# Transposing the last third of a graph's attention values behind the next graph's first bilinear scores

**Profiler page.** How to read it: one execution, slowest core, us unless ns; L and a number is a source line. 1 busy time by engine, 2 the same in 40 slices (tenths; PEclk the granted TensorE clock), 3 DMA queues, 4 the chain that set the end, 5 groups by cost and what they waited for, 6 DMA issues and landing times.

```text
span 1845.7 us, 47276 instructions
## 1 busy us (share of the span) xinstructions
PE 1771.3 (96%) x14016; PEld 1659.1 (90%) x14016; DVE 1414.3 (77%) x4397; ACT 1049.6 (57%) x3052; POOL 520.4 (28%) x710
## 2 busy tenths in 40 slices
PE   5999999999999999999999999999999999999985
PEld 5999999999999999999999999999999999999973
DVE  4778778778778778778778778778778778777773
ACT  3366655566655566655566655566655566655554
POOL 2222223232223232223232223232223232223212
PEclk8999999999999999999999999999999999999986
DMA  4223232223232223232223222223222223222212
GB/s 141 74 62 89 74 82 60 67 69 88 74 82 59 68 70 88 74 81 60 68 70 88 74 80 60 68 71 88 74 76 63 68 71 88 74 75 63 68 47 67
DMA packets 132124, 136.75 MB, mean 74 GB/s; under 512 B 21632, under 2 KB 119680, under 8 KB 132096
## 3 DMA queue, kind: packets, MB, share of 16 engines
q1 hardware_dynamic: 132096, 136.41, 27.7%
HBM read 48.24 MB, written 12.58 MB: 33 GB/s over the span
## 4 chain that ended last, share of the span: by engine, by line
PE 91%; DVE 4%; ACT 2%; issue 1%; SPq 1%; DMA 1%; POOL 0%; POOLq 0%; DVEq 0%; ACTq 0%
PE psum L333 22%; PE psum L335 21%; PE psum L334 21%; PE psum L362 8%; PE psum L378 5%; PE psum L434 5%; PE psum L506 4%; PE psum L387 1%; PE psum L463 1%; PE psum L474 1%; DVE lin_lo_sb L854 1%; ACT lin_hi_sb L632 1%; ACT pvt_sb L611 1%; DMA scores_sb<-w_gnn 0%; SPq L275 0%
## 5 line engine op out<-in xcount | busy, mean ns | idle before, releaser
L690 ACT ACTIVATE probs_sb<-scores_sb,neg_max_sb 128x256 f32<-128x256 f32 x768 | 381.3, 499 | 92.5 <-DVE neg_max_sb L1022 92.3
L1022 DVE CUSTOM_DVE_ANT_0 scores_sb<-psum,amask_sb 128x256 f32<-128x256 f32 x768 | 291.5, 420 | 124.3 <-PE psum L506 119.3
L333 PE MATMUL psum<-act_hi_sb,w_hi_sb 128*128 128x256 f32 x1152 | 338.8, 294 | 9.6 <-DVE w_lo_sb L822 8.1
L335 PE MATMUL psum<-act_hi_sb,w_lo_sb 128*128 128x256 f32 x1152 | 327.7, 284 | 0.0
L334 PE MATMUL psum<-act_lo_sb,w_hi_sb 128*128 128x256 f32 x1152 | 327.7, 284 | 0.0
L333 PEld LDWEIGHTS psum<-act_hi_sb,w_hi_sb 128*128 128x128 f32 x1152 | 222.6, 193 | 22.8 <-issue 22.8
L605 ACT ACTIVATE probs_t_sb<-psum 128x512 f32<-128x512 f32 x320 | 186.0, 591 | 90.2 <-PE psum L362 81.2
L362 PE MATMUL psum<-ident_sb,probs_sb 128*128 128x128 f32 x1536 | 231.2, 277 | 3.7 <-ACT probs_sb L690 2.2
L334 PEld LDWEIGHTS psum<-act_lo_sb,w_hi_sb 128*128 128x128 f32 x1152 | 222.8, 193 | 0.0
L335 PEld LDWEIGHTS psum<-act_hi_sb,w_lo_sb 128*128 128x128 f32 x1152 | 222.4, 193 | 0.0
L362 PEld LDWEIGHTS psum<-ident_sb,probs_sb 128*128 128x128 f32 x1536 | 180.5, 142 | 13.3 <-ACT probs_sb L690 9.1
(11 more groups left out here) (107 smaller groups left out, 4602.7 us busy)
## 6 DMA issues: line engine op xcount, KB each, us to landing
qk_stack_sb<-qk_sb SPq DMA_DIRECT2D x1152, 64.0 KB, 2.0
xt_raw_sb<-xt SPq DMA_DIRECT2D x32, 384.0 KB, 3.2
x_rows_sb<-x SPq DMA_DIRECT2D x32, 384.0 KB, 3.1
out<-o_sb SPq DMA_DIRECT2D x32, 384.0 KB, 2.5
adj_rows_sb<-adj SPq DMA_DIRECT2D x32, 256.0 KB, 2.7
adjt_rows_sb<-adjt SPq DMA_DIRECT2D x32, 256.0 KB, 2.7
scores_sb<-w_gnn SPq DMA_DIRECT2D x3, 576.0 KB, 4.1
probs_sb<-w_gnn SPq DMA_DIRECT2D x3, 576.0 KB, 6.8
```

The costliest lines, as they stand in the source:

```text
L333: nc.tensor.matmul(dst, a_hi, b_hi, start=first, stop=False)
L335: return nc.tensor.matmul(dst, a_lo, b_hi, start=False, stop=last)
L690: last = nc.scalar.activation(probs[:, k % 3, i, :], scores[:, k % 3, i, :], ACT.Exp, bias=neg_max[:, k, i:i + 1], scale=-1.0, accum_out=p ...
L1022: last = nc.vector.tensor_tensor_reduce(out=scores[:, h % 3, i, :], in0=ring("qk", h)[:, i * S:(i + 1) * S], in1=amask[:, i, :], scale=-1. ...
```

**Starting point.**

| | before |
|---|---|
| median of 3 runs (lowest to highest) | 1847.32 us (1844.68 to 1849.12) |
| span of the profiled execution | 1845.7 us |
| TensorE matmul, busy | 1771.3 us (96%) |
| VectorE, busy | 1414.3 us (77%) |
| ScalarE, busy | 1049.6 us (57%) |
| GpSimd, busy | 520.4 us (28%) |
| mean granted TensorE clock | 0.983 |

**Reference program.**

```python
# first block, for each of two layers
m_left, m_right = h @ W_left.T, h @ W_right.T
u_left, u_right = h @ m_left.T / temper, h @ m_right.T / temper
u = u_left * (upper triangle and diagonal of adj) + u_right * adj_tri.T
e = exp(u) * adj
h = relu(layer_norm(e / sum(e) @ (h @ W_lin.T + b_lin)))
...
x1 = layernorm(x + h)
# second block, 12 heads of 32 features
q, k, v = x1 @ Wq + bq, x1 @ Wk + bk, x1 @ Wv + bv
scores = where(adj > 0, q @ k.T / sqrt(32) + beta * adj, -9e15)
out = layernorm(x1 + softmax(scores) @ v)
```

**Change tried.** On TensorE, `transpose_values(2, t - 1)` goes behind `bilinear(0, 0)`. On ScalarE, `exponential(0, 0)` goes ahead of the first two copies of the transposed x1. On VectorE, `project(0, 3)` goes ahead of `read_values(2, t - 1)`, and `mask_scores(0, 0)` ahead of `normalise_x1`. Nothing is computed in another way.

```diff
@@ TensorE
                 if older:
                     head_values(2, t - 1)
+                bilinear(0, 0)
                 if older:
                     transpose_values(2, t - 1)
-                bilinear(0, 0)
                 bilinear(0, 1)
                 transpose_x1(0)
@@ ScalarE
                 if older:
                     copy_values(2, t - 1)
+                exponential(0, 0)
                 x1_transposed(0)
                 x1_transposed(1)
-                exponential(0, 0)
                 x1_transposed(2)
@@ VectorE
                 project(0, 2)
+                project(0, 3)
                 if older:
                     read_values(2, t - 1)
-                project(0, 3)
+                mask_scores(0, 0)
                 normalise_x1()
-                mask_scores(0, 0)
                 mask_scores(0, 1)
```

**Estimate beforehand.** TensorE was taken to bound the kernel. A new wait of 0.8 us less 0.23 us returned leaves some 0.6 us in each of 30 graphs, 18 us in all: 1866 us, range 1853 to 1876.

**Effect.** New time over old: 1.009, so slower.

The changed kernel takes 1863.06 us (median; 1860.41 to 1865.86) against 1846.04 us before (four runs of each; the page before has three of them): ratio 1.009, 95% interval 1.0075 to 1.0104. That is 17.0 us, or 0.57 us if it is shared out over the 30 bodies with both an older and a next graph.

A forecast was written before the change was run, and what follows sets the result against it.

The forecast's parts named there:

- The prize that wasn't won: TensorE's 0.50 us idle behind the last third's value matmuls, 15 us over 30 bodies, would mostly become a wait for m_lo.
- Two terms that cancelled: On TensorE, 0.29 us of transposes and the first bilinear half only change places; the second half starts at 904.97 as before.
- The size of the new wait: The chain behind the transposes, laid end to end, puts x1's transposes on TensorE at about 907.5 instead of 906.72: 0.8 us.
- What is returned: TensorE's 0.23 us wait for the second half's masking is returned, so the projection behind starts some 0.6 us later.
- The sum: Over the graphs, 30 times 0.6 us is 18 us more, 1866 us in all.
- The step that holds only beside the late transposes: VectorE's earlier masking of the first half fits into GpSimd's 0.96 us, from the scaled read's end to the next step.

**Why the prediction was right, and which of its terms were off.**

- **The main cause.** In the changed kernel the last third of the older graph's attention values is transposed behind a whole bilinear half (the scores of one half of the rows): 3.50 us behind the start of the matmuls that sum these values, instead of 1.58 us. Behind these transposes hang VectorE's scaled read, GpSimd's addition, and the normalisation of x1, which overwrites what the addition reads. At the end of this chain TensorE waits for x1 before it can transpose it: 23.2 us in total against 3.6 us before. With the link taken away (the old third of x1 kept aside and x1 normalised ahead of the scaled read and of VectorE's masking of the first half's scores, nothing of TensorE's order undone) the changed kernel took 1846.8 us instead of 1863.06, while the same edit moved the kernel before by 2.4 us only. With the transposes alone put back in front of the first half, 11.6 of the 17.0 us went. So the loss is shown to come from this wait for x1, most of it through the place of the transposes.
- **The prize that wasn't won.** The prediction said that the 0.50 us of idle time behind those matmuls would only change its name, from ScalarE's copy of the values to m_lo, the low parts of the projections that VectorE makes and the first bilinear half needs. It did: TensorE idles 0.58 us for m_lo, 16.2 us in 28 bodies, where the wait for the copy fell by 14.7 us. With m_lo computed ahead of the layer norm's statistics this wait went, and the changed kernel took 1845.69 us, 17.4 us less: it lay on the path in full.
- **Two terms that cancelled.** The prediction let the transposes and the first half change places without gain or loss, so that the second half starts as before. It starts 0.07 us earlier (3.64 us behind the start of the value matmuls, 3.71 us before): the transposes, taken at 0.29 us, cost 0.14 us between the halves, and m_lo comes 0.08 us later than the copy did. That the two nearly cancel was luck. It also shows that in this body the cut through the bilinear matmuls costs TensorE no time of its own.
- **The size of the new wait.** The prediction laid the chain behind the transposes end to end and had x1's own transposes 0.8 us later. Measured from the value matmuls: 6.28 us behind them instead of 5.46, so 0.82 us. (TensorE's idle time in the record is shorter, 0.66 us, as the ends of its matmuls are modelled: before, the transposes of x1 began at 906.72, 0.16 us ahead of the recorded end of the matmuls in front of them, 906.88.) The working carries over: the scaled read, and with it x1, came 1.73 us later. Before, x1 was ready at 905.77 and TensorE came to it at 906.72, 0.95 us later, of which 0.04 us is the way from VectorE's end to TensorE's start (915.08 to 915.12 in the changed kernel). That left 0.91 us to spend, and 1.73 less 0.91 is 0.82 us.
- **What is returned.** The prediction took back 0.23 us per body, TensorE's wait for the masking of the second half, which a later TensorE no longer meets. That wait, 7.2 us of weight loads before, went. The projection behind started 0.63 us later in the body read, forecast 0.6, and a body is 0.62 us longer on the mean.
- **The sum.** Forecast were 30 times 0.6, so 18 us, and 1866 us in all; measured were 17.0 us and 1863.06 us. Of the 2.9 us between the totals, 0.7 us is rounding (1847.32 and 18 make 1865.3 us), 1.3 us is the time before, which a fourth run brought from 1847.32 to 1846.04 us, and 1.0 us is the loss itself. The bodies lost about what was forecast, 0.62 us each, which would be 18.6 us in 30; in the two profiled executions the last stretch, some 88 us at a granted clock below 1.00, was 2.5 us shorter after the change. The prediction had no such term, and no run shows its cause.
- **The step that holds only beside the late transposes.** The prediction took the earlier masking of the first half for free, since it fits into GpSimd's addition. In the changed kernel it does: the addition ends at 914.06, the masking at 914.21, and the normalisation begins 0.14 us behind the end of the addition, as it did before (904.90 behind 904.76). But the orders of VectorE and ScalarE are not free in themselves. With the transposes put back alone, the kernel took 1851.42 us, 4.6 us above the one before (1846.85 us beside it), because the masking waits for the first half and x1 waits for the masking. What the changed kernel would take with the old orders of these two engines, and TensorE's new one, was not tried.

**What to carry to other kernels.**

When a step is moved back on the busiest engine to let it skip a wait, ask two things of the old timeline: what the step that moves up would wait for in its place, and what hangs behind the step that moves back. Lay that second chain end to end, through other engines and through buffers that are overwritten, up to where it comes back to the busiest engine; the time for which its result lies ready today before the busiest engine takes it (here x1's 0.95 us, from 905.77 to 906.72) is the slack that is spent first. A buffer that one engine must have read before another writes it can be the link, and a copy of just the part that is read late removes it: here it took 16 us off the changed kernel.

**What the runs showed of the hardware.**

One thing was not expected. VectorE's addition of two 128x128 operands in SBUF (L870) took 0.29 us at the median, before as after, and 0.46 us in the body shown, where it ran beside GpSimd's addition of 913.33 to 914.06. In the kernel with the third of x1 kept aside it took 0.46 and 0.60 us beside two GpSimd operations:

```profile
906.03 0.73 POOL L1187 TENSOR_TENSOR o_sb<-o_sb,u_sb 128x256 f32<-128x256 f32 x1 [2.33 <-DVE o_sb L794]
...
906.45 0.46 DVE L872 TENSOR_TENSOR u_sb<-u_sb 128x128 f32<-128x128 f32 x1
...
907.52 0.73 POOL L1212 TENSOR_TENSOR u_sb<-u_sb,adjt_rows_sb 128x256 f32<-128x256 f32 x1 [0.76 <-ACT u_sb L644]
907.79 0.60 DVE L872 TENSOR_TENSOR u_sb<-u_sb 128x128 f32<-128x128 f32 x1
```

Each of the slow ones ends 0.14 to 0.15 us behind the end of the GpSimd operation beside it (906.91 behind 906.76, 908.39 behind 908.25, and 914.21 behind 914.06 in the changed kernel). The Trainium skill ("SBUF — State Buffer", Who interferes with whom) says that a VectorE instruction with two SBUF inputs contends with a GpSimd instruction that reads SBUF; these rows agree, with 0.17 to 0.31 us. In the changed kernel it cost next to nothing: the normalisation behind it began 0.14 us behind the end of the same GpSimd addition, as it did before the change.
